# Columns, x1 transposes, dots and layer 2 each placed later in the static orders of a DLRM tower kernel

### What is the reference?

```python
def reference(dense_ctx, ids, tbl_0..tbl_38, W_top1, b_top1, W_top2, b_top2, W_top3, W0, W1):
    e = jnp.stack([tbl_f[ids[:, f]] for f in range(39)], axis=1)      # (512, 39, 16)
    x0, xk, outs = e, e, []
    for W in (W0, W1):                                                # W0: 39*39 -> 128, W1: 39*128 -> 128
        Wr = W.reshape(39, xk.shape[1], 128)
        xk = jnp.einsum('bid,bjd,ijh->bhd', x0, xk, Wr)
        outs.append(xk)
    z = jnp.sum(jnp.concatenate(outs, axis=1), axis=-1)               # (512, 256)
    h = jnp.concatenate([z, dense_ctx], axis=1)                       # (512, 272)
    h = jnp.maximum(h @ W_top1 + b_top1, 0.0)                         # 512
    h = jnp.maximum(h @ W_top2 + b_top2, 0.0)                         # 256
    return h @ W_top3
```

### What was edited?

Only numbers in the tables change; no instruction is added, removed or resized. Columns moves 1.2 positions later on TensorE, 1.04 on ScalarE and 0.98 on VectorE; x1 by 0.94, 0.83 and 0.97; the dots by 0.9 to 1.0 on TensorE and ScalarE. Layer 2 starts 1.6 to 2.0 positions later and its matmuls stand closer together; some tower steps move by up to 0.8.

```diff
 TENSOR = dict(first=-3.51, second=(-3.43, -3.32, -3.09, -2.19, -1.71, -0.56),
-              tile=(-0.0, 1.0, 2.0, 3.0, 4.0, 6.0), sum_squares=5.68, columns=-0.86, x1=8.68,
-              dot=(10.74, 10.9, 11.77, 12.05))
-SCALAR = dict(first=-2.73, high=(-1.73, -1.71, -0.8, -0.66, 4.2, 4.84), squares=2.8, sums=6.9, columns=0.41,
-              x1=10.57, dot=(12.12, 12.27, 13.05, 13.06))
+              tile=(-0.0, 1.0, 2.0, 3.0, 4.0, 6.0), sum_squares=5.68, columns=0.34, x1=9.62,
+              dot=(11.72, 11.9, 12.74, 12.95))
+SCALAR = dict(first=-2.73, high=(-1.73, -1.71, -0.8, -0.66, 4.2, 4.84), squares=2.8, sums=6.9, columns=1.45,
+              x1=11.4, dot=(13.04, 13.16, 13.9, 13.92))
 VECTOR = dict(product=(-4.16, -4.1, -3.16, -1.71, -1.14, -0.22), low=(-2.36, -1.86, -1.18, -0.66, 2.03, 3.28),
-              squares=2.5, split=(-6.51, -6.31, -5.53, -5.32, -5.15), columns=0.72, x1=8.88)
+              squares=2.5, split=(-6.51, -6.31, -5.53, -5.32, -5.15), columns=1.7, x1=9.85)
...
-GROUP_TENSOR = (dict(layer2=6.22, rate=2.58, tower=(23.18, 26.7, 31.41)),
-                dict(layer2=6.11, rate=2.84, tower=(24.45, 27.61, 30.02)),
-                dict(layer2=6.49, rate=2.72, tower=(22.71, 30.79)))
+GROUP_TENSOR = (dict(layer2=8.1, rate=2.8, tower=(24.0, 27.1, 31.41)),
+                dict(layer2=8.1, rate=2.9, tower=(24.45, 27.61, 30.3)),
+                dict(layer2=8.1, rate=3.1, tower=(23.2, 30.79)))
```

### What does the profiler show before the change?

How to read it: one execution, slowest core, us unless ns; L and a number is a source line. 1 busy time by engine, 2 the same in 40 slices (tenths; PEclk the granted TensorE clock), 3 DMA queues, 4 the chain that set the end, 5 groups by cost and what they waited for, 6 DMA issues and landing times.

```text
span 246.7 us, 3996 instructions
## 1 busy us (share of the span) xinstructions
PE 206.6 (84%) x1212; PEld 163.0 (66%) x1212; DVE 183.6 (74%) x340; ACT 147.8 (60%) x280; POOL 151.9 (62%) x161
## 2 busy tenths in 40 slices
PE   0286477598876799999998979999999699999796
PEld 0132235375554587888785868888868589888795
DVE  1487595889996969997989779799897878861201
ACT  2033445387866576768686748496977384965202
POOL 4777777777777877777777777777777750000000
PEclk9999959589999799999999999999999799999999
DMA  5402517162111111110111111111011110000000
GB/s 167 104 7 64 142 29 201 28 178 70 17 32 9 32 13 27 17 33 9 28 15 28 17 23 17 30 14 31 12 33 11 26 14 23 8 24 8 0 3 0
DMA packets 15592, 9.51 MB, mean 39 GB/s; under 512 B 7937, under 2 KB 14913, under 8 KB 15570
## 3 DMA queue, kind: packets, MB, share of 16 engines
q1 hardware_dynamic: 10578, 7.96, 11.6%
q0 software_dynamic: 4992, 1.29, 6.1%
HBM read 6.50 MB, written 0.00 MB: 26 GB/s over the span
## 4 chain that ended last, share of the span: by engine, by line
PE 37%; POOL 34%; issue 13%; DMA 8%; DVE 6%; ACT 1%; SPq 0%; DVEq 0%; POOLq 0%
POOL gathered L414 31%; PE tower L768 6%; PE copies L718 6%; DMA gathered<-table,rows 6%; PE sums L804 4%; POOL tenth L414 3%; PE sums L732 3%; PE sums L734 3%; PE sums L733 3%; PE ring L757 3%; PE ring L758 2%; PE ring L759 2%; DVE turned L494 2%; DMA gathered<-tenth 1%; DVE prod L506 1%
## 5 line engine op out<-in xcount | busy, mean ns | idle before, releaser
L414 POOL DMA_INDIRECT gathered<-table,rows x144 | 140.1, 973 | 43.9 <-issue 39.0
L514 DVE TENSOR_TENSOR prod_lo<-prod,prod_hi 128x512 fp32r<-128x512 f32 x96 | 65.7, 698 | 4.2 <-ACT prod_hi L592 4.1
L506 DVE TENSOR_TENSOR prod<-first,copies 128x512 f32<-128x512 f32 x96 | 64.0, 681 | 3.8 <-ACT first L583 3.0
L592 ACT CAST prod_hi<-prod 128x512 fp32r<-128x512 f32 x96 | 58.0, 626 | 7.9 <-DVE prod L506 7.8
L718 PE MATMUL copies<-turned,sel_sb 128*128 128x512 bf16 x112 | 42.8, 435 | 23.3 <-DVE turned L494 23.2
L626 ACT COPY dots<-ring 128x320 f32<-128x320 f32 x62 | 42.7, 750 | 9.2 <-PE ring L759 8.3
L732 PE MATMUL sums<-prod_hi,w_hi 128*128 128x512 f32 x96 | 47.2, 491 | 0.6 <-DVE prod_lo L514 0.3
L768 PEld LDWEIGHTS tower<-dots,w_sb 128*128 128x128 f32 x234 | 37.2, 192 | 4.6 <-issue 0.8
L768 PE MATMUL tower<-dots,w_sb 128*128 128x128 f32 x234 | 39.2, 277 | 0.2 <-ACT dots L626 0.2
L733 PE MATMUL sums<-prod_lo,w_hi 128*128 128x512 f32 x96 | 38.4, 400 | 0.0
L734 PE MATMUL sums<-prod_hi,w_lo 128*128 128x512 f32 x96 | 38.3, 399 | 0.0
(11 more groups left out here) (92 smaller groups left out, 256.8 us busy)
## 6 DMA issues: line engine op xcount, KB each, us to landing
diag<-columns SPq DMA_DIRECT2D x128, 20.0 KB
w_sb<-w SPq DMA_DIRECT2D x13, 192.0 KB, 2.6
gathered<-table,rows POOLq DMA_INDIRECT x144
wt_sb<-wt SPq DMA_DIRECT2D x4, 256.0 KB, 2.8
sel_f<-sel SPq DMA_DIRECT2D x1, 448.0 KB, 3.2
w0a<-w_ij SPq DMA_DIRECT2D x1, 448.0 KB, 4.7
w0b<-w_ji SPq DMA_DIRECT2D x1, 448.0 KB, 6.5
tenth<-table,rows POOLq DMA_INDIRECT x12, 2.3
```

The source lines that it names most:

```text
L414: return pool.indirect_dma_start(to, None, table, bass.IndirectOffsetOnAxis(ap=rows[:, at:at + 1], axis=0))
L506: nc.vector.tensor_tensor(prod[:, m % NPROD, :], first[:, k % 2, :], copies[n % 3][:], ALU.mult)\
L514: nc.vector.tensor_tensor(prod_lo[:, m % NPART, :], prod[:, m % NPROD, :], prod_hi[:, m % NPART, :], ALU.subtract).then_inc(lo_ready, 1)
L592: nc.scalar.copy(prod_hi[:, m % NPART, :], prod[:, m % NPROD, :]).then_inc(hi_ready, 1)
```

### What were the times without the change?

| | before |
|---|---|
| median of three runs | 247.23 us |
| profiled execution, its own time | 248.52 us |
| span of its profile | 246.7 us |
| TensorE busy | 206.6 us (84%) |
| VectorE busy | 183.6 us (74%) |
| ScalarE busy | 147.8 us (60%) |
| GpSimd busy | 151.9 us (62%) |
| mean granted TensorE clock | 0.958 |
| chain that ended last | PE 37%, POOL 34%, issue 13%, DMA 8%, DVE 6% |

### What happened to the run time?

Run time went up by 1.9%.

The change made the kernel slower: 252.69 us median of 10 runs, against 247.87 us for the kernel before in the same comparison, a ratio of 1.0187 with a 95% interval of 1.0155 to 1.022. The profiled executions have spans of 250.6 and 246.7 us.

A forecast was written before the change was run, and what follows sets the result against it. It took the gathers to set the pace until block 14, then gapless TensorE work of about 53 us; 247.2 + 0.4 (layer 2) + 0.2 (GpSimd held back) gave about 247.8 us, range 246.0 to 250.0.

The forecast's parts named there:

- From block 14 on TensorE has work without a gap: TensorE from 193.97 us to the end: no gaps, so the end is block 14's transpose plus about 53 us of work.
- the sum of that step: End of the kernel: time of block 14's transpose plus the TensorE work behind it in the order, about 53 us.
- Three more layer 2 matmuls behind block 14: Third group's layer 2 on TensorE: 31 instead of 28 matmuls behind block 14's first copy, adding about 0.4 us.
- Until block 14 the kernel goes at the pace of the gathers: Blocks before 14: gathers set the pace, so gains by fewer waits there vanish into the wait for gathers.
- Some 5 us of GpSimd's idle time: GpSimd before its 144 main gathers: of 43.9 us idle, 39.0 is fixed issue time, some 5 us waits for other engines.
- the tenths that were added for GpSimd held back at its pace waits: GpSimd's pace waits: backlog from the denser layer 2 can hold it back some tenths; 0.2 us in the sum.
- The way to the faster side that was named: Pace waits released sooner by earlier tiles, and an earlier first product: 2 of GpSimd's 5 us back, giving 245.4 us.
- the base of 247.2 us: Starting time of the forecast's sum, to which 0.4 and 0.2 us were added.
- Dots, x1 and columns stay on the same side of the first copy of block 14: Order around block 14's first copy (position 94.49): these three do not cross it; only layer 2's added matmuls were counted.

### Why was the prediction wrong?

The forecast was 247.8 us, some 0.2% slower; the kernel took 252.69 us, 1.87% more than the 247.87 us of the kernel before.

**The main cause.** The late x1 and dots of block 14 made the drain at the end 2 us longer; of all parts of the loss it is the only one whose mechanism is shown. The drain is the stretch between the first copy of block 15 and the copy of its sums; it took 15.36 us before the change and 17.38 us after, 2.0 of the 3.9 us between the two profiles. x1 (the transposed result of the first layer) and the dots of block 14 now come one tile later. Three things come together. The low part of x1 is late on VectorE, and VectorE's sum of the tower's hidden layer stands behind it. The relu of the tower, which was not moved, now stands ahead of the evictions of the dots on ScalarE and waits 1.50 us for that sum. And TensorE, which needs a bank for the third dot, had a whole tile to do between the second dot and the third and now has one matmul there: it stands idle for 1.21 us. TensorE is idle for 1.25 us in all in this stretch, where it was never idle before; the other 0.8 us lies in the rows of the same 99 instructions, busy 16.13 instead of 15.36 us, and was not broken down.

It is shown from both sides. With x1 and the dots of that one block late and all else as before, the kernel took 251.26 us against 249.11 us (ratio 1.0079, 1.0043 to 1.0115) with a drain of 17.09 us. With that block alone put back in the changed kernel the ratio was 1.013 (1.008 to 1.018) where the change has 1.0187, with a drain of 15.64 us. With the relu alone moved behind the evictions the drain was 16.37 us, with x1 alone put back 16.45 us, each about 1 us less. These are not two separate parts that add up by proof: putting x1 back also halves the idle time before the third dot (0.61 us), and no kernel had both.

The other part of the loss is the late layer 2. With layer 2 and the tower steps alone moved the ratio was 1.0057 (1.0012 to 1.0102); with columns late as well, and x1 and the dots early, it was 1.0111 (1.0056 to 1.0166) with a drain of 15.44 us. By the medians this part may be as large as the drain or larger, and its mechanism is open (below). Block 14 (0.79%) and this (1.11%) together make 1.9%, the whole of the change, so the late x1 and dots of the other fifteen blocks show no cost of their own that these intervals could tell.

**From block 14 on TensorE has work without a gap, so the end is the time of its transpose plus the work behind it in the order.** This is the step that failed. The prediction counted which items stand behind block 14, and did not ask whether each could start when its turn came. In the trace before TensorE had no gap, as ScalarE and VectorE had x1 and the dots ready in time; the change moved exactly these. The part that no gather can hide was counted as work only, and its drain grew by 2.0 us, 1.21 us of it one wait for an eviction. In the sum of that step, the transposed data of block 14 was ready 1.4 us later (195.28 instead of 193.91 us), where nothing had been forecast, and what lies behind it took 55.3 instead of 52.8 us, 2.5 us more where 0.4 had been forecast.

**Three more layer 2 matmuls behind block 14 cost 0.4 us.** Right in kind, too small in size. Six TensorE instructions of layer 2 were taken for six matmuls of the program, but each of the 117 fp32 matmuls of 128 columns shows as two instructions: that line's instructions in the trace before (duration in ns min/median/max, first and last start, then the shape with its own count) are these:

```profile
L768 PE MATMUL tower<-dots,w_sb x234: 270/275/422, 88.4 to 215.0; 128*128 128x128 f32 x117
```

The chain of work that ended last, in the trace after, has six such instructions in 0.67 us, so a matmul is 0.22 us, and the three were 0.67 us. The Trainium skill has in "FP8 and Floating Point Precision", section "TensorE Precision Notes", that true fp32 takes four passes through the array; an estimate by that is 4 x 128 columns at 2.4 GHz, 0.21 us, and the trace agrees. Counted from block 6 on, where TensorE becomes nearly full, five matmuls more stand behind (its first copy is at position 38.49; of the first group's layer 2, 12 stood ahead of it and 7 do now), an estimate of 1.1 us from these rows. No run confirms it. With layer 2 and the tower steps alone moved the ratio gives some 1.4 us, but in that profile the stretch from block 6 to block 15 grew by only 0.27 us (113.17 us), and 1.89 of its 2.2 us lay ahead of block 6.

**Until block 14 the kernel goes at the pace of the gathers, and what the blocks gain there vanishes.** True before, not after. In the changed kernel the first copy of block 14 came 1.27 us after its transposed data was ready, with TensorE busy all the while. In the stretch from block 6 to block 15 TensorE waited 4.7 us for gathered data before the change and not once after it. That stretch took 114.20 us with the change, 114.16 us with block 14 put back and 114.21 us with the relu moved: three kernels within 0.05 us, which points to TensorE's pace, while kernels with early dots took 111.8 to 116.0 us. (The late dots with layer 2 put back took 116.22 us; there TensorE had long waits in front of layer 2.) So the slack against the gathers was used up. From 55 to 235 us the late x1 brings short waits of TensorE for its low part (1.8 us in six times, none before), and fewer waits for gathered data (5.5 us instead of 11.4 us).

**Some 5 us of GpSimd's idle time are waits for other engines (the pace waits, on tiles and copies of earlier blocks), which could shrink or grow.** They were none. Each such wait is 0.3 us long, as long as the issue gap between two gathers, and GpSimd's idle time before its main gathers was 43.9 us before and after. So the tenths that were added for GpSimd held back at its pace waits (0.2 us in the sum) were nothing either. The way to the faster side that was named, 2 us back from these waits, did not exist (and 2 us off the base of 247.2 us are 245.2 us, not the 245.4 that it gave). What the prediction took as fixed is the time of the gathers themselves, and that moved: they were busy for 140.1 us before and 142.0 us after, and for up to 143.6 us in the other kernels.

**Dots, x1 and columns stay on the same side of the first copy of block 14, so their move was priced at nothing.** They do stay on the same side. The price holds for columns alone, as far as the runs can tell: the ratio was 0.9984 (0.9941 to 1.0026). It fails for x1 and the dots. Their move also binds layer 2: with layer 2 and the tower steps put back to their early place the kernel took 257.87 us against 248.09 us. In it layer 2 waited 5.9 us for the last evictions of its groups, and GpSimd's idle time rose from 43.9 to 47.8 us; how the loss divides between the two was not tried.

**What stays open.** The two profiles differ by 3.9 us, the medians by 4.8 us. Of the 3.9 us, 2.0 are the drain, 1.3 lie between block 6 and block 15 and 0.6 before block 6. For the last two no run shows the cause: layer 2 gives 1.1 us only by the count, and the gathers of the changed kernel took 1.9 us longer in themselves. Such a difference stands between kernels of equal time too (with columns alone late the gathers took 142.5 us at a ratio of 0.9984), so it may be chance; with one profile of each kernel this was not settled. Columns and layer 2 late together gave more than the two apart; the intervals overlap, and whether that is real is open as well.

### What carries over to other kernels?

When a table of a software pipeline is shifted later, look first at the drain: the last blocks' chains have little behind them to fill the engine, so a shift that shows no cost in fifteen blocks can be paid there once. Here block 14 alone made 0.8%, and it could have kept its old place while the rest moved. Shift every in-order engine's table together, those of the rare items too: with one relu left in place the third dot waited 1.21 us, and 0.23 us with the relu moved along. And look at the longest of a group of waits before the sum is called slack.

### What did the runs show of the hardware that was not expected?

GpSimd's gathers have a gap of 0.3 us between them, and the trace puts it down to "issue" or to TensorE without a difference in length: the idle time before the 144 main gathers was 43.9 us in nine of the ten kernels. Real pace waits showed only in the tenth, the changed kernel with layer 2 put back, with a longest wait of 1.7 us. The gathers themselves are less even: the same 144 took 140.1 to 143.6 us in the ten traces. TensorE's granted clock was not what separated the kernels: the slower one had the higher mean, 0.980 against 0.958. In the trace before, TensorE was idle for 2.05 us ahead of block 14 and its clock was 0.86 in the 12 us that followed; after the change it was idle for only 0.13 us in the 4 us from 190 to 194 us, and the clock in the following 12 us was 1.00.
